# Five order tables of an eight-layer transformer kernel rewritten, with every instruction kept

## The chip, the cores and the metric

The kernel runs on all 8 cores of one Trainium2 chip, one row of the batch of 8 on each core; the cores exchange nothing. The time is that of the slowest core for one execution, in microseconds of the device (us). Each core has a matmul engine (PE, TensorE), a vector engine (DVE), a scalar engine (ACT), a general engine (POOL, GpSimd) and SyncE (SP), which here only issues loads. Each engine runs its instructions strictly in the order in which the program wrote them, and waits on semaphores for what the others make.

## The reference

Four layers, each a kind of attention to a context and a feed-forward part, every one behind a layer norm and added to x (128 x 512 on a core, float32):

```python
x = x + autocorrelation(ln(x), ctx, ctx)                       # L0: FFT correlation, top 9 lags, softmax
x = x + ln(x) @ round_to_8_bits(weight).T + bias               # L0
x = x + attention(ln(x), ctx, Wq, bq, Wkv, bkv, Wo, bo)        # L1: 32 query heads, 8 key heads of 128
x = x + base(ln(x)) + gated_low_rank_experts(ln(x))            # L1: 8 experts of rank 16
x = x + group_norm(...)                                        # L2
x = x + unpermute(gelu(permute(ln(x)) @ up) @ down)            # L2: 16 groups of 32
x = x + causal_rotary_attention(ln(x), ctx, Wq, Wk, Wv, Wd)    # L3
h = silu(ln(x) @ nf4(w1).T) * (ln(x) @ nf4(w2).T)              # L3: hidden size 1376
x = x + h @ nf4(w3).T
```

`nf4(w)` divides each block of 64 weights by its largest magnitude, replaces each by the nearest of 16 fixed numbers and multiplies back. This is computed on the chip from the float32 weights. It depends on no activation, so it can be done at any time before the last layer.

## The kernel before

The 128 rows of x lie on the 128 partitions. The work of each engine is written as several threads (Python generators), and a table of text says how they are put together into the engine's one queue:

- `c`, the chain: the norms and layers above, each step behind the one before it. Eight norms; attention runs over 8 key heads with 4 query heads each.
- `s`, the code steps: the NF4 decoding in 17 tiles of up to 128 x 1024. For a tile DVE finds each block's largest magnitude and its inverse (L1198 to L1202), POOL multiplies (L504), ACT makes one sign per level (L924, called a sign below; the first one of a tile is L941), DVE adds each sign into a sum (L1217, called a sum below), POOL makes four of the levels as clipped slopes (L533, L542, L547), which DVE adds once (L1221) and then scales (L1228).
- `k`, keys and values: matmuls with the context, their copies, and for the last attention their rotation (L1080 to L1082 on DVE, `krot`).
- `w`, the maximum of the 8-bit weights (L1171, L1174) and its scale (L1177, `w8_scale`) with the small matmul between them that spreads it over the partitions.
- `t`, turning of decoded codes on PE and ACT's copy of them; `n`, POOL's multiplication of a tile; `p`, the first sign of a tile.
- on SP: `i` first loads, `k`, `q`, `o` the key, query and output weights (each into a ring of two slots, so the load of a third waits for the matmul that used the first), `l` the loads of the experts' layer.

The first loads of the codes' tiles are issued on ACT (L811), the rest of the loads on SP (L396). `in_turn` reads such a table: a letter is a thread, the number says how many of its steps come next.

```python
def in_turn(order, **threads):
    ...
    for turn in order.split():
        for _ in range(int(turn[1:])):
            said[turn[0]] = next(threads[turn[0]], "over")
```

In the startup, the correlation on ACT first scales the key bias `bk` once the four bias loads are there (L822; the load of `bo` comes last), then copies the context's spectra (L825); DVE multiplies them with the query's spectra (L996), PE makes the correlation from that. Later PE makes the weights' spectra in four groups, and DVE multiplies each (L1028).

Of the kernel before, what the change touches and what calls it, by code (L numbers as in the profile page):

```python
# [181 lines left out]
def turned_before(n):  # L182
# [3 lines left out]


SYNC_ORDER = (
    "i12 k5 o2 i1 o1 k1 q3 k1 q1 k1 q1 l2 q1 l2 k1 l2 o1 i2 l1 k1 q1 i2 l1 k1 i1 l1 q1 l1 o1 l1 q1 l1 o2 l6 q1 l3 o1 l4 o1 k1 l4 k1 q1 o1 k4 q1 o1 q2 o1 q2 "
    "o1 q1 o4 "  # L190
)
TENSOR_ORDER = (
    "c3 k3 w2 c1 w1 c2 k2 c2 k1 c2 t1 c2 k1 c3 t1 k1 c6 t1 c1 k1 c1 t1 c6 t1 c2 t1 c2 t1 c4 t1 c5 t1 k1 c3 t1 c4 k1 t1 k1 t1 c3 t1 c1 k1 c3 t1 c1 k1 c2 t1 "
    "c1 k1 c1 t1 c3 t2 k1 c4 t1 c1 t1 k1 c20 t1 c10 t1 c3 t1 c1 t4 c1 t1 c1 t1 c1 t1 c1 t2 c2 t2 c1 "
)
SCALAR_ORDER = (
# [5 lines left out]
)  # L202
VECTOR_ORDER = (
# [4 lines left out]
)  # L208
GPSIMD_ORDER = (
    "n2 c1 s11 n1 s1 c2 s3 c2 s8 n1 s3 c1 s3 n1 s11 n1 s11 n1 s11 n1 s9 k2 s4 n1 s5 c2 s2 k1 s2 k1 s4 n1 s1 c3 k1 s4 c1 n1 s7 k1 s4 c1 s2 n1 s3 c1 k1 s6 c1 "  # L210
    "s5 c1 n1 s6 c1 s4 k1 s2 n1 c1 s6 c1 s2 n1 s5 c1 s7 k1 n1 c1 s11 n1 s1 c1 s12 n1 s12 "
)


# [1095 lines left out]
```

## Time and profile before

| | us |
|---|---|
| median of 3 runs (lowest to highest) | 416.35 (416.2 to 417.28) |
| the profiled execution | 416.52 |
| its span on the slowest core, core 7 | 414.7 |
| spans of the eight cores | 409.9 to 414.7 |

| engine | busy us | share of the span |
|---|---|---|
| DVE | 351.6 | 85% |
| POOL | 312.5 | 75% |
| PE | 311.8 | 75% |
| ACT | 298.0 | 72% |

A busy time is the sum of what the engine's instructions took, in one execution, on core 7. The span runs from the core's first instruction to its last. A bracket behind a row of a timeline is the idle time of the engine just before it, and what ended it.

### The profile page before, as it was taken

Reading aid. Unit: us, or ns where it says so; the run is one execution under the profiler, and the core shown is the slowest. Engines: PE = TensorE matmul, PEld = TensorE weight load, DVE = VectorE, ACT = ScalarE, POOL = GpSimd, SP = SyncE. Lnnn points to the kernel's source line nnn. Section 1 sums busy time; section 2 is a strip of 40 time slices with the busy share of each in tenths; the row PEclk is TensorE's granted clock in tenths of the full one; section 3 lists DMA queues with packets and bytes.
Section 4 is the critical chain, followed back from the end, with each engine's and each line's share of the span. In section 5 each row is a group of like instructions: output and inputs, shape, how many; then the busy total and the mean of one; then the engine's idle time right before and its main releaser. Section 6 shows DMA issues by size and latency. Waiting matters only on the chain. (4 is left out here: it accounts for less than half of the span.)

```text
span 414.7 us, 5387 instructions; the slowest of 8 cores (409.9 to 414.7 us)
## 1 busy us (share of the span) xinstructions
PE 311.8 (75%) x1696; PEld 233.0 (56%) x1696; DVE 351.6 (85%) x473; ACT 298.0 (72%) x531; POOL 312.5 (75%) x248
## 2 busy tenths in 40 slices
PE   0769769799879897494637649499788696979966
PEld 0354559768637563362337518497555373459955
DVE  2396998879789888998899897999999989899883
ACT  0632488998999997957317874698889688977940
POOL 0954469969996999988454967889797989859960
PEclk9988979999889989889566987979999999879989
DMA  7957644688970957361110212712656404100000
GB/s 190 255 164 253 189 167 157 212 295 247 340 283 3 209 195 229 116 240 51 51 51 2 57 45 73 282 48 91 219 194 247 136 17 176 62 2 2 0 0 27
DMA packets 16796, 57.82 MB, mean 139 GB/s; under 512 B 4992, under 2 KB 6528, under 8 KB 12416
## 3 DMA queue, kind: packets, MB, share of 16 engines
q1 hardware_dynamic: 14320, 48.89, 35.8%
q10 hardware_dynamic: 2448, 8.59, 6.6%
q8 instruction: 14, 0.23, 0.2%
q14 instruction: 14, 0.11, 0.1%
HBM read 57.21 MB, written 0.26 MB: 139 GB/s over the span
## 5 line engine op out<-in xcount | busy, mean ns | idle before, releaser
L1217 DVE SCALAR_TENSOR_TENSOR ps<-sign,ps 128x1024 f32<-128x1024 bf16 (+1 forms) x170 | 201.9, 1188 | 17.5 <-ACT ps L941 5.0
L924 ACT ACTIVATE sign<-v,shift 128x1024 bf16<-128x1024 f32 (+1 forms) x170 | 183.6, 1124 | 6.1 <-DVE ps L1217 3.6
L547 POOL TENSOR_TENSOR pooled<-pooled,slope 128x1024 f32<-128x1024 f32 (+1 forms) x51 | 116.1, 2277 | 3.4
L533 POOL TENSOR_SCALAR slope<-v 128x1024 f32<-128x1024 f32 (+1 forms) x68 | 69.0, 1014 | 6.4 <-POOL pooled L547 1.9
L564 PE MATMUL ps<-xnT,q_ring 128*128 128x128 f32 x512 | 67.8, 297 | 1.4 <-ACT xnT L817 1.4
L564 PEld LDWEIGHTS ps<-xnT,q_ring 128*128 128x128 f32 x512 | 66.5, 214 | 2.2 <-ACT xnT L817 2.2
L564 PE MATMUL ps<-o_ring,oT 128*128 128x512 f32 x128 | 59.5, 609 | 1.0 <-ACT oT L868 0.8
L504 POOL TENSOR_TENSOR v<-v,inv 128x1024 f32<-128x1024 f32 (+1 forms) x17 | 31.3, 1839 | 35.5 <-DVE inv L1202 35.4
L542 POOL TENSOR_SCALAR slope<-slope 128x1024 f32<-128x1024 f32 (+1 forms) x51 | 51.4, 1009 | 2.9
L564 PEld LDWEIGHTS ps<-o_ring,oT 128*128 128x128 f32 x128 | 23.6, 195 | 26.1 <-issue 24.1
L564 PE MATMUL ps<-ctxT,kv_ring 128*128 128x128 f32 x128 | 19.3, 298 | 9.2 <-DVE krot L1082 5.3
L862 ACT ACTIVATE prob<-prob,recip 128x128 f32<-128x128 f32 x64 | 20.7, 417 | 6.0 <-DVE recip L1059 6.0
L845 ACT ACTIVATE prob<-ps,negmax 128x128 f32<-128x128 f32 x64 | 22.7, 377 | 3.3 <-DVE negmax L1044 3.2
L564 PEld LDWEIGHTS ps<-ctxT,kv_ring 128*128 128x128 f32 x128 | 17.4, 209 | 12.4 <-issue 11.6
L941 ACT ACTIVATE ps<-v,shift 128x1024 f32<-128x1024 f32 (+1 forms) x17 | 18.7, 1100 | 6.3 <-DVE region L1228 3.2
L564 PE MATMUL ps<-xnT,w12T 128*128 128x128 f32 x176 | 21.9, 289 | 0.6 <-DVE o_ring L1234 0.5
L564 PEld LDWEIGHTS ps<-xnT,w12T 128*128 128x128 f32 x176 | 21.5, 205 | 1.2 <-issue 0.7
L1221 DVE TENSOR_TENSOR ps<-ps,pooled 128x1024 f32<-128x1024 f32 (+1 forms) x17 | 20.3, 1192 | 1.5
L1198 DVE TENSOR_REDUCE absmax<-v 128x16 f32<-128x1024 f32 (+1 forms) x17 | 20.0, 1176 | 1.4 <-DVE region L1228 0.4
L817 ACT COPY xnT<-ps 128x512 f32<-128x512 f32 x6 | 3.5, 586 | 23.7 <-PE ps L573 23.6
L564 PE MATMUL ps<-region 128*128 128x128 f32 (+1 forms) x64 | 16.3, 422 | 4.6 <-DVE region L996 2.7
L564 PE MATMUL ps<-probT,w12T 128*128 128x512 f32 x16 | 10.0, 714 | 11.5 <-ACT probT L857 11.5
(178 smaller groups left out, 499.5 us busy)
## 6 DMA issues: line engine op xcount, KB each, us to landing
o_ring<-in_o SPq DMA_DIRECT2D x16, 1024.0 KB, 6.6
q_ring<-in_q SPq DMA_DIRECT2D x16, 1024.0 KB, 6.9
kv_ring<-in_kv SPq DMA_DIRECT2D x16, 512.0 KB, 6.1
v<-in_gates ACTq DMA_DIRECT2D x11, 512.0 KB, 5.2
v<-in_downs ACTq DMA_DIRECT2D x4, 512.0 KB, 3.7
region<-in_w SPq DMA_DIRECT2D x1, 1024.0 KB, 11.9
region<-in_wb SPq DMA_DIRECT2D x1, 1024.0 KB, 6.6
v<-in_downs ACTq DMA_DIRECT2D x2, 352.0 KB, 4.5
```

What stands on the lines that cost most here:

```text
L504: pool.tensor_tensor(blocks(tile_v(n)), blocks(tile_v(n)), across(inv, n), ALU.mult).then_inc(s_scaled, 1)
L533: pool.tensor_scalar(tile_slope(n, j % 2), v_n, factor * STEEP, -at * STEEP, ALU.mult, ALU.add).then_inc(s_pool_step, 1)
L542: pool.tensor_scalar(t if j else sum_n, t, low + rise, low, ALU.min, ALU.max).then_inc(s_pool_step, 1)
L547: pool.tensor_tensor(sum_n, sum_n, tile_slope(n, j % 2), ALU.add).then_inc(s_pooled if j == levels - 1 else s_pool_step, 1)
L564: return pe.matmul(o, l, r, start=first, stop=last)
L845: i = act.activation(prob[:, G % 2, h], scores(G)[:, chunk(h)], ACT.Exp, bias=negmax[:, h:h + 1], accum_out=sums[:, h:h + 1])
L862: i = act.activation(prob[:, G % 2, h], prob[:, G % 2, h], ACT.Copy, scale=recip[:, h:h + 1])
L924: act.activation(tile_sign(n, k), tile_v(n), ACT.Sign, bias=shift[:, SIGNED[k + 1]:SIGNED[k + 1] + 1], scale=shifts[SIGNED[k + 1]][0]).the ...
L941: act.activation(tile_sum(n), tile_v(n), ACT.Sign, bias=shift[:, k:k + 1], scale=shifts[k][0]).then_inc(s_first, 1)
L1198: dve.tensor_reduce(a, blocks(tile_v(n)), AX.X, ALU.max, apply_absolute_value=True)
L1217: dve.scalar_tensor_tensor(tile_sum(n), tile_sign(n, k), half_rise(SIGNED[k + 1]), tile_sum(n), ALU.mult, ALU.add).then_inc(s_step, 1)
L1221: dve.tensor_tensor(tile_sum(n), tile_sum(n), pooled_part(n), ALU.add).then_inc(s_added_pool, 1)
```

## The change

Only the five tables are other ones. They hold the same threads with the same numbers of steps, so every engine has the same instructions and every load is still made; only which thread comes next differs. The head of the tables of ACT and DVE, before and after:

```diff
 SCALAR_ORDER = (
-    "s3 c2 p2 s1 k2 c1 s2 c1 s1 k1 s1 k1 c1 k1 s7 k1 c1 s3 p1 c1 t1 s3 c3 s3 k1 c1 s2 c2 p1 c1 k1 s1 c1 s1 c1 s1 c1 s1 c1 t1 s1 c1 s2 c1 t1 s1 c1 s3 c2 p1 "
...
+    "s1 c1 s2 c2 s1 p2 c1 s3 k2 s5 k1 s1 c1 s3 k2 c1 s1 p1 s2 k1 c1 s1 k1 s3 t1 c2 s1 c1 s1 t1 c1 p1 k1 c1 s2 c1 s3 t1 k1 c1 s1 c1 s2 c2 t1 s1 c1 s1 p1 t1 "
...
 VECTOR_ORDER = (
-    "c1 s2 c3 w2 c2 w1 s1 w1 c1 w1 s1 w1 s1 c2 s1 c1 w1 s4 c2 s1 c1 s8 c1 s1 c1 s4 c1 s2 c1 s2 c1 s5 c1 s5 c1 s4 c1 s2 c1 s5 c1 s5 k2 c1 s6 c1 s2 c1 s6 c1 "
...
+    "c2 s2 c2 w2 c2 s1 w1 s3 w1 c1 w1 s1 c1 w1 c1 s1 c1 w1 s4 c2 s1 c1 s9 c1 s4 c1 s1 c1 s4 c1 s6 c1 s3 k2 s3 c1 s1 c1 s6 c1 s4 c1 s3 c1 s2 c1 s5 c1 s4 c2 "
...
```

The line numbers of the changed kernel are one lower than those of before from here on, since its SP table is a line shorter.

The start of ACT's queue, before. `v` is the ring of code tiles, `region` here holds the spectra:

```order
L811 DMA v<-in_gates 128x1024 x3
L924 ACT_TABLE_LOAD
L924 ACTIVATE sign<-v,shift 128x1024
L822 ACTIVATE bk<-bk 128x8
L825 COPY region<-ps 128x2048
L941 ACTIVATE ps<-v,shift 128x1024
L924 ACTIVATE sign<-v,shift 128x1024
```

and after:

```order
L810 DMA v<-in_gates 128x1024
L821 ACT_TABLE_LOAD
L821 ACTIVATE bk<-bk 128x8
L810 DMA v<-in_gates 128x1024 x2
L923 ACTIVATE sign<-v,shift 128x1024
L824 COPY region<-ps 128x2048
L828 ACTIVATE ps<-ps,neg 128x128 x4
L923 ACTIVATE sign<-v,shift 128x1024
```

The scaling of `bk` moved ahead of two of the three loads of code tiles and of the first sign; these now stand between it and the copy of the spectra.

PE in the middle of the startup, before: keys, the maximum of the 8-bit weights (L624), the lags' weights turned (L573), the maximum spread over the partitions (`wmax_all,ones`), then the weights' spectra and, as the second half of the same row, the products with them:

```order
L564 MATMUL ps<-ctxT,kv_ring 128x128 x4
L564 MATMUL ps<-kv_ring,ctxT 128x128 x4
L624 MATMUL ps<-ident,wmax 1x128
L573 MATMUL ps<-ident,region 128x128 x4
L564 MATMUL ps<-wmax_all,ones 128x1
L564 MATMUL ps<-region 128x512 x8
```

and after:

```order
L563 MATMUL ps<-ctxT,kv_ring 128x128 x4
L563 MATMUL ps<-kv_ring,ctxT 128x128 x4
L572 MATMUL ps<-ident,region 128x128 x4
L563 MATMUL ps<-region 128x512 x4
L563 MATMUL ps<-wmax_all,ones 128x1
L563 MATMUL ps<-region 128x512 x4
```

The spreading matmul moved behind the four spectra, and L624 ahead of the keys. DVE at the same place, before, from the scale of the second code tile to the x sum of the correlation (L1031):

```order
L1198 TENSOR_REDUCE absmax<-v 128x16
L1200 TENSOR_SCALAR inv<-absmax 128x16
L1202 RECIPROCAL inv<-inv 128x16
L1177 TENSOR_SCALAR w_scale<-ps 128x1
L1028 TENSOR_TENSOR region<-ps,region 128x512 x4
L1180 RECIPROCAL w_inv<-w_scale 128x1
L1182 TENSOR_SCALAR region<-region,w_inv 128x2048
L1217 SCALAR_TENSOR_TENSOR ps<-sign,ps 128x1024
L1185 TENSOR_SCALAR region<-region 128x2048
L1217 SCALAR_TENSOR_TENSOR ps<-sign,ps 128x1024
L1031 TENSOR_TENSOR x<-ps,x 128x512
```

and after:

```order
L1173 TENSOR_REDUCE wmax_all<-ps 1x1
L1216 SCALAR_TENSOR_TENSOR ps<-sign,ps 128x1024 x3
L1176 TENSOR_SCALAR w_scale<-ps 128x1
L1027 TENSOR_TENSOR region<-ps,region 128x512 x4
L1179 RECIPROCAL w_inv<-w_scale 128x1
L1181 TENSOR_SCALAR region<-region,w_inv 128x2048
L1216 SCALAR_TENSOR_TENSOR ps<-sign,ps 128x1024
L1030 TENSOR_TENSOR x<-ps,x 128x512
L1184 TENSOR_SCALAR region<-region 128x2048
```

Three sums moved ahead of `w_scale` and the four products, and one 8-bit step (L1184) behind the x sum. DVE behind attention 0, before, from the x sum to the next norm's `xn`:

```order
L1065 TENSOR_TENSOR x<-ps,x 128x512
L1087 TENSOR_SCALAR thr_b<-thr_b 128x1
L1217 SCALAR_TENSOR_TENSOR ps<-sign,ps 128x1024
L978 BN_STATS stats<-x 128x6
L980 BN_AGGR mean_var<-stats 128x2
L1080 TENSOR_TENSOR krot<-ps,cosk 128x128
L1081 TENSOR_TENSOR krot<-ps,sink 64x128
L1082 TENSOR_TENSOR krot<-ps,sink 64x128
L1217 SCALAR_TENSOR_TENSOR ps<-sign,ps 128x1024 x3
L983 TENSOR_SCALAR xn<-x,mean_var,rstd 128x512
```

and after:

```order
L1064 TENSOR_TENSOR x<-ps,x 128x512
L1086 TENSOR_SCALAR thr_b<-thr_b 128x1
L977 BN_STATS stats<-x 128x6
L979 BN_AGGR mean_var<-stats 128x2
L1216 SCALAR_TENSOR_TENSOR ps<-sign,ps 128x1024
L982 TENSOR_SCALAR xn<-x,mean_var,rstd 128x512
L1216 SCALAR_TENSOR_TENSOR ps<-sign,ps 128x1024 x2
L1079 TENSOR_TENSOR krot<-ps,cosk 128x128
```

Three sums and the rotation of a key no longer stand between the x sum and `xn`.

On SP the loads of the two first query weights, of the first output weight and of the cosines now follow the second key weight directly; before, two more key weights, both first output weights and the 8-bit bias stood ahead of the query weights, and a fifth key weight too.

## Rows read from the trace of the kernel before

**Rows 1.** windows by stage; columns: window, its length, each engine's busy us and instructions

```profile
core 7: us, PE busy (x) PEld busy (x) DVE busy (x) ACT busy (x) POOL busy (x), PEclk, DMA share, GB/s
54.65:110.59 55.94, 46.40 (x307) 39.56 (x308) 47.41 (x51) 51.42 (x114) 47.53 (x36) 0.92 0.66 219
110.59:172.31 61.72, 51.99 (x255) 35.08 (x253) 53.92 (x61) 56.89 (x113) 53.55 (x38) 0.94 0.56 176
172.31:245.79 73.48, 42.57 (x225) 31.50 (x225) 66.92 (x114) 46.37 (x59) 50.33 (x46) 0.78 0.26 86
245.79:364.99 119.20, 96.53 (x508) 69.29 (x508) 108.63 (x128) 92.44 (x182) 102.52 (x77) 0.90 0.38 135
364.99:414.70 49.71, 39.97 (x260) 35.77 (x260) 39.15 (x42) 31.09 (x40) 32.11 (x27) 0.90 0.02 6
```

**Rows 2.** waits of DVE: what waited, for what; us in total, times, longest

```profile
DVE ps L1217 <- ACT ps L941: 5.0, 4, 2.4
...
DVE x L1240 <- PE ps L564: 4.8, 1, 4.8
...
DVE region L1028 <- PE ps L564: 2.9, 4, 1.7
...
DVE wmax L1171 <- DMA region<-in_w: 1.1, 1, 1.1
```

**Rows 3.** DVE's timeline in the startup

```profile
17.92 1.22 DVE L996 TENSOR_TENSOR region<-ps,region 128x1024 f32<-128x1024 f32 x1 [3.77 <-ACT region L825]
...
35.18 0.69 DVE L1028 TENSOR_TENSOR region<-ps,region 128x512 f32<-128x512 f32 x1 [1.66 <-PE ps L564]
...
38.49 0.69 DVE L1028 TENSOR_TENSOR region<-ps,region 128x512 f32<-128x512 f32 x1 [0.17 <-PE ps L564]
...
48.69 5.22 DVE L1217 SCALAR_TENSOR_TENSOR ps<-sign,ps 128x1024 f32<-128x1024 bf16 x4
...
54.65 0.69 DVE L978 BATCH_NORM_STATS2 stats<-x 128x6 f32<-128x512 f32 x1
```

**Rows 4.** costliest groups of instructions: the signs on ACT

```profile
L924 ACT ACTIVATE sign<-v,shift 128x1024 bf16<-128x1024 f32 (+1 forms) x170 | 183.6, 1124 | 6.1 <-DVE ps L1217 3.6
```

**Rows 5.** DVE's timeline behind attention 0

```profile
172.31 0.69 DVE L1065 TENSOR_TENSOR x<-ps,x 128x512 f32<-128x512 f32 x1
...
175.15 0.29 DVE L1080 TENSOR_TENSOR krot<-ps,cosk 128x128 f32<-128x128 f32 x1
...
179.88 0.54 DVE L983 TENSOR_SCALAR xn<-x,mean_var,rstd 128x512 f32<-128x512 f32 x1
```

**Rows 6.** ACT's timeline at the start: start, us, line, operation

```profile
9.64 1.03 ACTq L811 DMA_DIRECT2D v<-in_gates  x2
...
15.85 0.21 ACT L822 ACTIVATE bk<-bk 128x8 f32<-128x8 f32 x1 [1.72 <-DMA bo<-in_bo]
15.97 1.85 ACT L825 COPY region<-ps 128x2048 f32<-128x2048 f32 x1
```

**Rows 7.** DMA issues: KB each, median us from issue to landing

```profile
bo<-in_bo SPq DMA_DIRECT2D x1, 256.0 KB, 8.0
...
bk<-in_bk SPq DMA_DIRECT2D x1, 4.0 KB, 5.8
```

**Rows 8.** DVE's timeline in attention 0, first and last of seven waits

```profile
71.34 0.18 DVE L1059 RECIPROCAL recip<-sums 128x4 f32<-128x4 f32 x1 [1.03 <-ACT prob L845]
...
156.37 0.29 DVE L1080 TENSOR_TENSOR krot<-ps,cosk 128x128 f32<-128x128 f32 x1 [1.48 <-ACT vv L881]
```

**Rows 9.** POOL's timeline behind attention 0

```profile
178.65 0.23 POOL L466 TENSOR_SCALAR var<-mean_var 128x1 f32<-128x1 f32 x1 [0.17 <-issue]
```

**Rows 10.** DVE's timeline at the start of attention 1

```profile
255.69 0.69 DVE L1053 TENSOR_TENSOR rot_a<-ps,cosT 128x512 f32<-128x512 f32 x1 [2.08 <-PE ps L564]
```

**Rows 11.** DVE's timeline in the tail

```profile
394.49 1.90 DVE L1217 SCALAR_TENSOR_TENSOR ps<-sign,ps 128x704 f32<-128x704 bf16 x2 [0.99 <-ACT ps L941]
...
396.30 0.68 DVE L1234 TENSOR_TENSOR o_ring<-ps,o_ring 128x512 f32<-128x512 f32 x1
```

More of the change, by code:

```diff
@@ L188 @@
 SYNC_ORDER = (
-    "i12 k5 o2 i1 o1 k1 q3 k1 q1 k1 q1 l2 q1 l2 k1 l2 o1 i2 l1 k1 q1 i2 l1 k1 i1 l1 q1 l1 o1 l1 q1 l1 o2 l6 q1 l3 o1 l4 o1 k1 l4 k1 q1 o1 k4 q1 o1 q2 o1 q2 "
-    "o1 q1 o4 "
+    "i12 k3 i1 q3 o2 i1 k5 i2 q1 k1 l2 q1 l1 q1 l2 i1 l2 i1 k1 l1 q1 k1 l1 o1 l2 q1 o1 l4 o1 l3 q1 l3 o1 l1 o1 k1 l4 q1 l2 o2 l1 k4 q1 o1 k1 q3 o2 q2 o2 q1 "
+    "o3 "
 )
 TENSOR_ORDER = (
-    "c3 k3 w2 c1 w1 c2 k2 c2 k1 c2 t1 c2 k1 c3 t1 k1 c6 t1 c1 k1 c1 t1 c6 t1 c2 t1 c2 t1 c4 t1 c5 t1 k1 c3 t1 c4 k1 t1 k1 t1 c3 t1 c1 k1 c3 t1 c1 k1 c2 t1 "
-    "c1 k1 c1 t1 c3 t2 k1 c4 t1 c1 t1 k1 c20 t1 c10 t1 c3 t1 c1 t4 c1 t1 c1 t1 c1 t1 c1 t2 c2 t2 c1 "
+    "c3 w2 k2 c2 w1 c1 k2 c2 k1 c1 k1 c1 k1 c1 t1 c1 k1 t1 c2 k1 c1 t1 c4 t1 c1 t1 c3 t1 c7 t1 c3 t1 c2 k1 c3 t1 c7 t1 c3 t1 c1 k1 c1 t1 c3 k1 c1 t1 c1 k1 "
+    "c1 t1 c4 k1 t1 c1 t1 c1 k1 c2 k1 t1 c2 t1 k1 c2 t1 c3 t1 c11 t1 c10 t1 c4 t1 c3 t1 c2 t1 c2 t3 c2 t1 c1 t1 c1 t2 c2 t2 c1 "
 )
 SCALAR_ORDER = (
[5 rows of a table removed]
[5 rows of a table added]
 )
 VECTOR_ORDER = (
[4 rows of a table removed]
[3 rows of a table added]
 )
 GPSIMD_ORDER = (
-    "n2 c1 s11 n1 s1 c2 s3 c2 s8 n1 s3 c1 s3 n1 s11 n1 s11 n1 s11 n1 s9 k2 s4 n1 s5 c2 s2 k1 s2 k1 s4 n1 s1 c3 k1 s4 c1 n1 s7 k1 s4 c1 s2 n1 s3 c1 k1 s6 c1 "
-    "s5 c1 n1 s6 c1 s4 k1 s2 n1 c1 s6 c1 s2 n1 s5 c1 s7 k1 n1 c1 s11 n1 s1 c1 s12 n1 s12 "
+    "c1 n2 s9 n1 s6 c2 s3 c2 s2 n1 s4 c1 s9 n1 s9 n1 s11 n1 s13 n1 s12 n1 s5 k2 s1 c1 s5 n1 s1 c1 k1 s5 c2 s1 k1 c1 s2 c1 n1 s1 k1 s8 k1 s2 c1 n1 s1 k1 s3 "
+    "c1 k1 s5 c1 n1 s2 c1 s8 c1 s2 n1 s3 c1 s3 k1 s3 c1 s2 n1 s3 c1 s2 c1 s9 n1 s9 n1 c1 s5 n1 s19 "
 )
```

13 rows, old and new, of tables (SCALAR_ORDER, VECTOR_ORDER) are left out of this document.

## The prediction

> **What bounds the kernel now.** I read the page first, for the share of each engine, then the windows by stage, then the chain of waits of DVE, and the timelines only where a term needed them. The profiled core's span is 414.7 us and its execution took 416.52 us, so 1.8 us lie outside the span; the median of the runs shown is 416.35 us, 0.17 us under the profiled one. All sums below are made against 416.5 us.
>
> The windows cut the span at five steps of the chain that every layer must pass: the statistics of the norm ahead of attention 0 (54.65), a key point in the middle of attention 0 (110.59), the sum that adds attention 0 to x (172.31), the last norm before attention 1 (245.79), and the sum that adds attention 1 (364.99) [rows 1]. The reader should see that no stage has the same second limit. DVE is the busiest engine everywhere after the startup, but in attention 0 ACT is as full: 51.42 of 55.94 us and 56.89 of 61.72 us, so it has only 4.5 + 4.8 = 9.3 us of idle time there, and DVE has 8.5 + 7.8 = 16.3 us [rows 1]. In the experts' stage ACT is busy 46.37 of 73.48 us and DVE 66.92 us [rows 1]: there DVE alone is scarce. This difference carries the forecast, because the change shifts work between these two stages.
>
> The waits of DVE show what it lacks: once attention runs, ScalarE's results or matmuls, and hardly ever a load; the one load shown is that of the 8-bit weights, 1.1 us [rows 2]. So better times for loads cannot pay by loads that come sooner; they can only pay by the order of the work.
>
> **The change part by part.** Every instruction of before is still there. What differs is how many code steps (sums, signs, pooled rises, scales: the NF4 decoding, which has no place of its own) stand ahead of each step of the chain. I counted them in the two orders and priced them: a sum on DVE takes 5.22/4 = 1.3 us in a row of four [rows 3], a sign on ACT 1.1 us [rows 4], a rotated key 3 x 0.29 = 0.9 us [rows 5].
>
> *Startup, to 54.65.* On ACT two loads and a sign are now behind the scaling of `bk` and ahead of the 1.85 us copy of the spectra. The copy starts at 15.97 now, right behind `bk`, which waits for the last bias load [rows 6]. The two issues took 1.03 us [rows 6] and a sign takes 1.1 us [rows 4], so with the bias landing where it does the copy, and DVE's first complex product behind it (17.92 [rows 3]), come 2.1 us later. But in the trace that bias load took 8.0 us [rows 7] while the two gate loads, 1 MB issued from 9.64 on [rows 6], ran beside it; now they are issued only after it has landed. With the 5.8 us of the key bias, issued shortly ahead of it [rows 7], it would land about 2.2 us sooner and the copy would start as before. The bounds of this edit are therefore 0 and 2.1 us; I take 0.7, nearer to no loss, since what held a 256 KB load up for 8.0 us is mostly what ran beside it. The Trainium skill, "DMA: Bandwidth & Descriptors", section "Issuing engines are not separate DMA queues", says that loads issued by different engines run on the same 16 DMA engines and interleave; by that rule ACT's gate loads did take bandwidth from SP's bias and this edit would cost about nothing, where the landing time of the row alone makes it 2.1 us.
>
> The second edit of the startup is on PE and DVE. The tiny matmul that spreads the weights' maximum moves behind the four groups of weight spectra, and its reader `w_scale` stands on DVE ahead of the four products L1028. These ran from 35.18 to 38.49 as the spectra came [rows 3]; now all four wait until the last spectrum is done, about 38.5, and DVE puts three sums (3.9 us) into the gap. From 38.6 the four products take 4 x 0.7 = 2.8 us and end at 41.4 instead of 39.2, but the next 8-bit steps that stood between them and the x sum have partly moved behind it. Counted to 54.65, DVE has two more sums to do (2.6 us) and loses less time waiting: its four waits for the spectra, 2.9 us in all [rows 2], become one of about 1.3 us. That is 2.6 - 1.6 = +1.0 us. If the spectra start later by the 2.1 us above, all of it shifts. Central value for the startup: 0.7 + 1.0 + 0.3 for the spectra behind a late copy = **+2.0 us**, bounds +1.0 and +4.0.
>
> *Attention 0, 54.65 to 172.31.* Ahead of the sum at 172.31 DVE has four more sums than before, two of them already counted: +2.6 us. ACT, ahead of its last head output, has three more signs, a first sign and a copy of turned codes; of these one sign is ahead of the stage's start, and a key's two small copies fall into it instead: 2 x 1.1 + 1.1 + 0.6 + 0.6 = 4.5 us, at the pace of the rows about 4.1. In the first half ten sums more than before stand ahead of the middle, in the second half six fewer. Unhidden, ACT's load gives +4.1. In the other direction, half of DVE's waits in this stage (seven of 0.8 to 2.4 us between 71.34 and 156.37, 10.0 us in all [rows 8]) may be filled by the sums: -5 + 2.6 = -2.4. Between -2.4 and +4.1 I take **+0.8**, the middle: ACT's 9.3 us idle can take in part of the load.
>
> *Experts and permuted FFN, 172.31 to 245.79.* Five sums and a key's rotation that stood here are gone, 6.5 + 0.9 = 7.4 us. Not all comes off, since the chain here has waits of its own. Behind the x sum, four sums and a rotation stand ahead of `xn` (172.31 to 179.88 [rows 5]), and POOL takes the variance up only at 178.65 [rows 9], behind code steps. Now one sum stands there and the rotation follows later: 3 x 1.3 + 0.9 = 4.8 us less, of which 0.3 return as a hand-over from POOL that nothing covers, **-4.5**. This needs POOL to be free at that moment. In its new order 7.9 us of code steps stand between the scaled tile and the variance; that tile waits for a scale on DVE which now stands four sums (5.2 us) further ahead of the x sum, so POOL is through at about the time the statistics come. Without that cover up to 4 us come back: the upper bound below. Two sums leave the group norm (-2.6), of which 1.1 us return as a wait for POOL's root: **-1.5**. Ahead of the sum that ends the permuted FFN there is one more sum, and a sign that waits for a 6 us matmul run: **+1.6**; a scale step in place of a sum makes **+0.6**, and -0.2 is left in the expert gate. Together **-4.0**, bounds -5.5 and 0.
>
> *Attention 1, to 364.99.* One sum and one rotation come here, 1.3 + 0.9 = 2.2 us. A quarter of the 2.08 us for which DVE stands idle ahead of the first rotation [rows 10] I count as filled: **+1.7**, bounds 0 (all of it filled) and +3.
>
> *Tail.* The hidden product (0.68 us) moves into the wait of 0.99 us for ScalarE [rows 11]: **-0.6**. The last 4.8 us, a wait for matmuls [rows 2], stay.
>
> On SP the queries' first two weights go out right behind the first keys and the second output weight much later. Each wait of a matmul for such a load was over before it counted, so I put both at nothing; what hides them is the ring of two slots, a whole head group of time.
>
> Sum: 2.0 + 0.8 - 4.0 + 1.7 - 0.6 = -0.1, so 416.4 us, or **416.3 us** on the scale of the median: no change that can be measured. The measurement of this kernel tells about 0.3% (1.25 us) from nothing.
>
> **The rivals.** *Faster.* The bias load does land sooner, so the copy is not late (startup +1.0), and the sums moved into attention 0 do fill DVE's waits (-2.4), with attention 1 at +1.2: 1.0 - 2.4 - 4.0 + 1.2 - 0.6 = -4.8, about 411.7 us. For it speaks that DVE idles 16.3 us in attention 0, against it that ACT, which has to feed each sum a sign, has only 9.3. *Slower.* ACT sets the pace of attention 0: every sign moved ahead of the head outputs lengthens it, +4.1 instead of +0.8, with the rest as it is: about 419.7 us. It decides from the point at which ACT's idle time in 54.65 to 172.31 cannot fall below some 8 us of the 9.3; for it speaks that ACT waits there for row maxima and sums that the chain makes, which more signs don't make sooner; against it that one half of the stage gets lighter on DVE. *The order changes nothing at all* since DVE's busy sum stays: that gives 416.5, inside my forecast, by another way: each stage would then keep its length.
>
> **How the numbers follow.** My forecast, gains and losses within 2 us of each other (414.3 to 418.3), gets 0.43; the faster rival 0.30, the slower 0.24, and 0.03 is left for what I have not thought of, on the slow side. The terms' bounds add to -7.5 and +11 if all fell alike; taken as independent they give about 3.5 us either way for eight in ten and, with the two rivals' times, 411.5 to 420.5. Of the forecast's own stretch, 0.25 of it lies over 0.3% faster and 0.15 over 0.3% slower: faster 0.30 + 0.11 = 0.41, same 0.26, slower 0.24 + 0.06 + 0.03 = 0.33.
>
> **What the changed profile would show.** DVE's first complex product at 18.6, not 20.0, if the loads made room. The four products together at about 38.6 to 41.4. The norm behind attention 0 3 us after the x sum instead of 7.6. The x sum of attention 0 at 175, if slower is right 178, if faster is right 171 to 172. ACT over 95% busy in attention 0. The last norm before attention 1 near 244.6 (245.79 + 2.0 + 0.8 - 4.0). Wrong I would be if a load came late after all, on the second key or the moved output weights, or if the granted clock of PE fell over longer stretches than before.

## The result: faster by 1.1%, and the profile after

The changed kernel took 412.76 us (median of 4 runs, 411.05 to 413.71), the kernel before 416.81 us beside it: a ratio of 0.9893, 95% interval 0.9848 to 0.9938. I had forecast 416.3 us, no change that can be measured, in a range of 411.5 to 420.5. The time lies in the range, but on the side of the faster rival. The same tables once more, in a later series (below), gave 410.01 us and a ratio of 0.9823 (0.9792 to 0.9854); that time lies 1.5 us below the range. The two differ by the clock granted to PE: 0.82 to 0.84 on the eight cores in the first profile, 0.85 to 0.92 in the second.

The stage lengths below are read from the trace at the steps at which the windows of before were cut [rows 1], both halves of attention 0 in one, the last stage up to the last sum into x; each is the median of the eight cores. The column of terms is my prediction's.

| stage, us | before | after | again | again minus before | my term |
|---|---|---|---|---|---|
| startup, to the norm's statistics | 52.85 | 53.50 | 51.98 | -0.9 | +2.0 |
| attention 0 | 117.59 | 119.02 | 118.29 | +0.7 | +0.8 |
| experts, permuted FFN | 73.64 | 69.09 | 69.10 | -4.5 | -4.0 |
| attention 1 | 118.29 | 116.17 | 116.20 | -2.1 | +1.7 |
| tail, to the last sum | 47.54 | 48.44 | 47.14 | -0.4 | -0.6 |

The two columns of after agree to 0.03 us in the third and fourth stage. In the others the first profile is 0.7 to 1.5 us longer; the lower clock is the difference that the traces show.

Not every row of the table is clear of the spread. In the startup the eight cores of one profile lie 3 to 4 us apart (50.67 to 54.65 in the profile before). The medians of the profiles with after's startup, over all runs below, are 51.75 to 53.50 us; a hybrid with before's startup has 52.38. So the startup is about unchanged. The tail has 47.14 us in a hybrid with before's tables there as well, so -0.4 is no difference either. The gain stands in the third and fourth stage.

The windows of the profile after, on its slowest core, core 1, by the same stages (columns as in [rows 1]):

```profile
core 1: us, PE busy (x) PEld busy (x) DVE busy (x) ACT busy (x) POOL busy (x), PEclk, DMA share, GB/s
0.00:53.80 53.80, 32.88 (x114) 20.82 (x115) 36.13 (x83) 23.16 (x30) 32.66 (x29) 0.87 0.67 207
53.80:173.94 120.14, 107.86 (x589) 80.04 (x588) 104.83 (x113) 110.90 (x229) 107.61 (x78) 0.86 0.65 200
173.94:243.62 69.68, 45.52 (x231) 34.27 (x229) 61.54 (x106) 39.04 (x50) 47.44 (x43) 0.71 0.27 89
243.62:360.32 116.70, 101.40 (x514) 73.79 (x515) 108.96 (x132) 96.37 (x186) 93.88 (x72) 0.85 0.38 138
```

The reader should set DVE's column beside [rows 1]. In the third stage 5.4 us of work are gone from it (66.92 to 61.54). In attention 0 it has 3.5 us more (47.41 + 53.92 = 101.33 to 104.83). In attention 1 it has the same to 0.3 us, although one sum and one rotated key more stand there, and its idle time falls from 10.6 to 7.7 us.

The start of ACT and of DVE after, on core 1, to be read beside [rows 3] and [rows 6], which are core 7's; first ACT's timeline, then the DMA issue, then DVE's timeline:

```profile
14.28 0.21 ACT L821 ACTIVATE bk<-bk 128x8 f32<-128x8 f32 x1 [11.82 <-DMA bo<-in_bo]
14.28 1.15 ACTq L810 DMA_DIRECT2D v<-in_gates  x2
15.54 1.15 ACT L923 ACTIVATE sign<-v,shift 128x1024 bf16<-128x1024 f32 x1 [1.05 <-issue]
16.59 1.85 ACT L824 COPY region<-ps 128x2048 f32<-128x2048 f32 x1
```

```profile
bo<-in_bo SPq DMA_DIRECT2D x1, 256.0 KB, 6.4
```

```profile
18.55 1.22 DVE L995 TENSOR_TENSOR region<-ps,region 128x1024 f32<-128x1024 f32 x1 [7.73 <-ACT region L824]
...
32.08 3.87 DVE L1216 SCALAR_TENSOR_TENSOR ps<-sign,ps 128x1024 f32<-128x1024 bf16 x3
35.92 0.16 DVE L1176 TENSOR_SCALAR w_scale<-ps 128x1 f32<-128x1 f32 x1
36.00 2.48 DVE L1027 TENSOR_TENSOR region<-ps,region 128x512 f32<-128x512 f32 x4
```

On this core the bias took 6.4 us to land instead of 8.0 [rows 7], so the key bias is scaled at 14.28 and not at 15.85, and the two loads and the sign behind it push the copy only from 15.97 to 16.59. Core 7 before was the latest of its eight in the startup, so these rows overstate both effects: the medians of the eight cores are 6.9 us to land before, 6.0 after and 6.3 in the repeat, and the copy starts at 15.3, 15.2 and 15.5. The four products stand in one run, here with no idle time ahead of them, from 36.0: not from 38.6 as I had worked out. PE's timeline says why, on this core:

```profile
26.70 2.01 PE L563 MATMUL ps<-ctxT,kv_ring 128*128 128x128 f32 x8
28.50 1.91 PE L563 MATMUL ps<-kv_ring,ctxT 128*128 128x128 f32 x8
30.46 0.74 PE L572 MATMUL ps<-ident,region 128*128 128x128 f32 x4
31.88 3.70 PE L563 MATMUL ps<-region 128*128 128x512 f32 x8 [0.68 <-ACT region L832]
35.51 0.38 PE L563 MATMUL ps<-wmax_all,ones 1*128 1x1 f32 x2
```

The keys' matmuls run up to the spectra. Before, PE stood idle for 3.65 us ahead of the lags' weights, which come just before the spectra:

```profile
31.77 0.63 PE L573 MATMUL ps<-ident,region 128*128 128x128 f32 x4 [3.65 <-DVE region L1024]
```

Two windows over the spectra alone, of before (the first) and of after:

```profile
33.07:38.49 5.42, 5.42 (x9) 2.45 (x10) 2.46 (x7) 2.46 (x4) 4.21 (x2) 0.69 1.00 317
```

```profile
31.88:35.58 3.70, 3.70 (x9) 1.51 (x9) 3.49 (x5) 3.70 (x6) 3.48 (x2) 1.00 0.55 206
```

The same matmuls took 5.42 us at a granted clock of 0.69 before, behind an idle stretch of PE, and 3.70 us at 1.00 now, behind the keys. The other cores show the same direction and not the same size. Before, the spectra took 5.2 to 6.7 us on the eight cores. In this profile they took 3.7 us on core 1, 4.5 on six cores and 6.4 on core 0, which ran them at 0.57 behind the same keys; in the repeat 3.7 on six cores and 4.5 on two. Ahead of `w_scale` DVE waited not at all on core 1, but 0.8 to 1.2 us on six cores and 3.0 on core 0; in the repeat 0 to 0.8. So the products end at 37.4 before, 38.0 after and 36.9 in the repeat (medians).

DVE and POOL behind attention 0, to be read beside [rows 5] and [rows 9]:

```profile
173.94 0.69 DVE L1064 TENSOR_TENSOR x<-ps,x 128x512 f32<-128x512 f32 x1
...
175.63 1.23 DVE L1216 SCALAR_TENSOR_TENSOR ps<-sign,ps 128x1024 f32<-128x1024 bf16 x1
176.77 1.37 DVE L982 TENSOR_SCALAR xn<-x,mean_var,rstd 128x512 f32<-128x512 f32 x1
```

```profile
175.80 0.22 POOL L465 TENSOR_SCALAR var<-mean_var 128x1 f32<-128x1 f32 x1 [1.34 <-DVE mean_var L979]
```

From the x sum to `xn` it is 2.8 us instead of 7.6, and it is POOL that waits, 1.34 us, for DVE's statistics: the cover that this term needed is there. These two distances are the same on all eight cores of either kernel.

### The profile page after: what moved, and what is told of

Read it like the earlier page. It is cut to its first block, busy times and chain, and to the rows that moved or that the text cites. A ratio compares the mean times of both kernels' runs of the same rounds, so it can differ in the third digit from the quotient of the medians.

```text
span 411.4 us, 5387 instructions; the slowest of 8 cores (404.6 to 411.4 us)
## 1 busy us (share of the span) xinstructions
PE 331.3 (81%) x1696; PEld 248.4 (60%) x1696; DVE 350.5 (85%) x473; ACT 299.7 (73%) x531; POOL 314.9 (77%) x248
## 4 chain that ended last, share of the span: by engine, by line
DVE 23%; PE 23%; ACT 10%; issue 8%; POOL 7%; DMA 3%; DVEq 1%; ACTq 0%; POOLq 0%; SPq 0%
PE ps L563 21%; DVE ps L1216 11%; ACT sign L923 5%; DMA o_ring<-in_o 3%; POOL pooled L546 3%; DVE u L1227 2%; DVE ps L1220 2%; PE ps L572 1%; DVE absmax L1197 1%; POOL slope L541 1%; POOL slope L532 1%; DVE rot_b L1054 1%; DVE rot_b L1053 1%; DVE xn L982 1%; ACT prob L844 1%
## 5 line engine op out<-in xcount | busy, mean ns | idle before, releaser
L563 PE MATMUL ps<-o_ring,oT 128*128 128x512 f32 x128 | 70.1, 699 | 2.0 <-DMA o_ring<-in_o 1.3
L563 PE MATMUL ps<-xnT,q_ring 128*128 128x128 f32 x512 | 68.8, 300 | 0.7 <-ACT xnT L816 0.7
L563 PEld LDWEIGHTS ps<-o_ring,oT 128*128 128x128 f32 x128 | 27.0, 222 | 32.5 <-issue 30.7
L563 PEld LDWEIGHTS ps<-ctxT,kv_ring 128*128 128x128 f32 x128 | 19.4, 227 | 13.4 <-issue 13.3
L563 PE MATMUL ps<-ctxT,kv_ring 128*128 128x128 f32 x128 | 20.8, 316 | 7.9 <-ACT w12T L880 6.1
L563 PE MATMUL ps<-xnT,w12T 128*128 128x128 f32 x176 | 26.4, 326 | 0.7 <-ACT xnT L816 0.7
L563 PEld LDWEIGHTS ps<-xnT,w12T 128*128 128x128 f32 x176 | 26.0, 241 | 1.0 <-ACT xnT L816 1.0
L563 PE MATMUL ps<-kv_ring,ctxT 128*128 128x128 f32 x128 | 20.3, 312 | 0.0
L496 POOL TENSOR_TENSOR qT<-rot_a,rot_b 128x512 f32<-128x512 f32 x8 | 10.2, 1270 | 11.9 <-DVE rot_b L1054 11.8
L563 PEld LDWEIGHTS ps<-kv_ring,ctxT 128*128 128x128 f32 x128 | 19.1, 228 | 0.0
```

What stands on the lines that cost most here:

```text
L563: return pe.matmul(o, l, r, start=first, stop=last)
```

## The experiments

All were timed beside the kernel before; ratios are to its runs. Several are hybrids: the tables of one kernel up to a step of the chain, the other's behind it, on all four computing engines. At the seam the counts of code steps differ, so steps that the first part has done already are left out of the second, and missing ones stand at the seam. SP's whole table is that of the first part.

**Loads alone.** SP's table of before in the changed kernel, and the reverse:

```diff
 SYNC_ORDER = (
-    "i12 k3 i1 q3 o2 i1 k5 i2 q1 k1 l2 q1 l1 q1 l2 i1 l2 i1 k1 l1 q1 k1 l1 o1 l2 q1 o1 l4 o1 l3 q1 l3 o1 l1 o1 k1 l4 q1 l2 o2 l1 k4 q1 o1 k1 q3 o2 q2 o2 q1 "
+    "i12 k5 o2 i1 o1 k1 q3 k1 q1 k1 q1 l2 q1 l2 k1 l2 o1 i2 l1 k1 q1 i2 l1 k1 i1 l1 q1 l1 o1 l1 q1 l1 o2 l6 q1 l3 o1 l4 o1 k1 l4 k1 q1 o1 k4 q1 o1 q2 o1 q2 "
...
```

> The changed kernel with the SP table of before: only the issue order of the loads goes back. Theory (the gain is made by where the code steps stand, and no load sets a wait): the time of the changed kernel stays, about 412.8 us, within 1 us. Rival (the gain is made by loads that come in better time): the gain goes back, about 416.8 us.

> The kernel before with the SP table of after, nothing else. Theory (order of the code steps): about 416.8 us, as before. Rival (loads): about 412.8 us.

Measured: 442.06 us (ratio 1.0614, 1.0587 to 1.0641) and 429.43 us (1.0310, 1.0288 to 1.0332). Both expectations missed by far: neither "no load sets a wait" nor "the loads make the gain" is right. The waits for loads, first of the changed kernel with the old SP table, then of the old kernel with the new one (what waited, for what; us in total, times, longest):

```profile
DVE ident_bf L1071 <- DMA mask<-in_mask: 12.9, 1, 12.9
...
PE ps L563 <- DMA kv_ring<-in_kv: 10.4, 2, 7.7
...
POOL x L474 <- DMA region<-in_bias: 9.3, 1, 9.3
```

```profile
PE ps L564 <- DMA o_ring<-in_o: 11.1, 2, 5.6
...
PE ps L564 <- DMA q_ring<-in_q: 4.1, 1, 4.1
```

With the wrong SP table a load stands on SP behind one that waits for a matmul of the other order, and comes when its user has long been waiting. All of the loss lies in the startup and attention 0, 143.34 and 128.22 us in attention 0; behind it the changed kernel with the old SP table has 69.09 and 116.19 us in the experts' stage and attention 1, the changed kernel's own; the kernel before with the new SP table has 72.79 and 118.64 us there, close to its own. So loads are no source of the gain there, but the SP table is not free: it has to go with the others.

**Shift or order, at the end of attention 0.** Both hybrids, DVE's table at the seam (the bar), the one kernel's own steps and what stands there now; the tables are cut to the last six steps ahead of the bar and the next dozen:

```diff
 VECTOR_ORDER, after up to attention 0, before behind it
-s5 c1 | c2 s1 c1 s2 k1 s5 c2
+s5 c1 | c2 k1 c1 s6 k1 s1 c2
 VECTOR_ORDER, before up to attention 0, after behind it
-s5 c1 | c1 s1 c1 k1 s3 c1 s6
+s5 c1 | s4 c2 s1 c1 s2 k1 s3
```

> The four engines' tables of after up to the sum that ends attention 0, those of before behind it; the four sums, two signs and four slopes that after has done more by then are left out of the first that follow. Theory (the shift pays: code steps done in attention 0 come off the experts' stage): startup and attention 0 +2.1 us, experts' stage about -4, the rest as before: about 415 us. Rival (the order inside the later stages makes the gain): about 418 us, since only the loss of the first two stages is there.

> The tables of before up to the sum that ends attention 0, those of after behind it; the four sums that are then missing stand right at the seam. Theory (the shift pays): the experts' stage gets its four sums back (+5.2), so of its -4.5 us nothing is left; attention 1 keeps its -2.1 and the tail its +0.9: about 416.3 us. Rival (the order inside the later stages): about 411 us.

The first took 414.76 us (0.9949, 0.9931 to 0.9968), as the theory had it, though not by its parts: startup and attention 0 took 170.1 us, no longer than before's 170.4, and the experts' stage gained 2.6 us instead of 4. That stage is 71.03 us: with before's order there and only the four sums done ahead, 1.8 to 2.6 of the 4.5 us are there (before's tables took 73.64 us, and 72.79 with the other SP table), and the order inside the stage makes the rest. Its attention 1 takes 118.77 us, as before. The second took 426.39 us (1.0241, 1.0210 to 1.0272) and answers neither way, since its seam made a new wait: the four slopes stand on POOL ahead of the variance, and DVE's timeline has

```profile
184.75 1.37 DVE L983 TENSOR_SCALAR xn<-x,mean_var,rstd 128x512 f32<-128x512 f32 x1 [4.71 <-POOL rstd L468]
```

13.1 us behind the x sum at 171.63. It shows the price of a missing cover, 4.7 us at this seam, where I had said up to 4; waits of 3.5 and 4.5 us for matmuls follow, and the stage takes 86.70 us in all. Its attention 1 is still 115.84 us.

**The clock, attention 1, ACT's start and one late load.** Four kernels side by side. The second is a hybrid at the last norm ahead of attention 1; the third and fourth change one place:

```diff
 SCALAR_ORDER, ACT's start
-    "s1 c1 s2 c2 s1 p2 c1 s3 k2 s5 k1 s1 c1 s
+    "s3 c3 s1 p2 c1 s3 k2 s5 k1 s1 c1 s3 k2 c
 SYNC_ORDER, one swap
-l2 q1 o1 l4
+l2 o1 q1 l4
```

> The changed kernel once more, unchanged, beside the three others, to see whether its low granted clock (0.82 to 0.84 in its profiled execution, against 0.89 to 0.90 before) belongs to the order or to that execution. If it belongs to the order: 412.8 us and a clock near 0.83 again. If to the execution: the last stage shortens from 48.4 to about 47.3 us, and the time comes to 410 to 411.5 us.

> The tables of after up to the last norm before attention 1, those of before behind it, with SP's of after. Theory (attention 1 gains by its own order, whatever came before it): that stage is back at 118.3 us, 2.1 above the changed kernel, so about 2 us slower than the changed kernel beside it. Rival (attention 1 gains because the stages before it left it in another state, with signs and slopes done ahead): it stays at about 116.2, and the time that of the changed kernel.

> The changed kernel with the start of ACT's queue as before: the two loads of code tiles and the first sign ahead of the key bias. By the landing time of the row (the bias lands no sooner without the loads beside it) the copy of the spectra comes about 2 us sooner and the norm behind it too. By my own term (the bias lands sooner once the loads are behind it) the copy starts within 0.7 us of where it does now and the time is the same.

> The changed kernel with one swap on SP: the third output weight is issued ahead of a query weight whose issue waits for a matmul at 106.7 us. Theory (PE's 1.35 us wait for that load at 120.1 us is passed on to the head outputs): attention 0 gets 0.5 to 1.3 us shorter. Rival (ACT sets the pace of attention 0 and covers the wait): no change.

The changed kernel again: 410.01 us, its last stage 47.14 us; the low clock did not belong to the order. It belonged to the first series, all four executions of which show 0.78 to 0.87. Granted clock and span of two of the repeat's cores:

```profile
core 0: 406.6 us, clock 0.858
...
core 5: 405.7 us, clock 0.916
```

The hybrid: 417.32 us (1.0006, 0.9989 to 1.0024), 7.3 us above the changed kernel, where I had expected 2. Its attention 1 takes 119.35 us: from its first rotation on its steps keep to those of before with a shift of 0.9 to 1.4 us, of which 0.6 is the norm's `xn`, at 2.00 us where before has 1.37. Some 4 us are the seam's: a sum, a rotated key and two signs stand there ahead of the norm's `xn`, and the stage before is 73.04 us. What counts is that attention 1 follows its own tables, whatever came before: 119.35 us here, and 115.84 us in the hybrid with the stages the other way round.

ACT's start as before: 409.82 us (0.9844, 0.9800 to 0.9889), against 410.01 us beside it: no difference. The startup is 51.75 against 51.98 us, and the copy starts at 15.1 against 15.5 (medians). My term for this edit (0.7, bounds 0 and 2.1) was of the right kind, and a little too large. The swap on SP: 410.30 us (0.9840, 0.9809 to 0.9871), no difference, and attention 0 keeps its 118.3 us. But this swap answers neither way. PE's wait for that load,

```profile
120.14 4.46 PE L563 MATMUL ps<-o_ring,oT 128*128 128x512 f32 x8 [1.35 <-DMA o_ring<-in_o]
```

in the profile after, stands on core 1 alone; the other seven cores of that profile and all eight of the repeat have no such wait. So there was nothing to remove. Core 1's attention 0 is 120.14 us, the other seven cores' 117.8 to 119.0, which speaks for the wait being passed on where it comes; no run shows it.

**Where in attention 1, and by which engine.** A hybrid at its middle, and POOL's order of before from the norm ahead of it on:

```diff
 VECTOR_ORDER, after up to the fifth key head of attention 1, before behind it
-c1 s1 k1 s3 | c1 s1 c1 s4 c1 s1 c1 s2
+c1 s1 k1 s3 | c1 s3 c1 s2 c1 s4 c1 s1
 GPSIMD_ORDER, from the last norm ahead of attention 1 on
-s3 k1 s2 | c1 n1 s1 k1 s3 c1 k1 s5
+s3 k1 s2 | c1 n1 c1 k1 s6 c1 s3
```

> The tables of after up to the middle of attention 1 (the row maximum of its fifth key head), those of before behind it; at that seam DVE's counts of code steps agree in both. Theory (attention 1 gains along its whole length): from the middle on the stage has the steps of before, so about 1.8 us of its 2.1 are lost, and the stage takes 118 us. Rival (all of it is made at the start of the stage, where DVE stood idle for 2.1 us ahead of the first rotation): it stays at 116.2 to 116.5 us.

> The changed kernel with POOL's order of before from the last norm ahead of attention 1 on; the five slopes that POOL has then done already are left out of the first that follow. Theory (attention 1 gains because DVE waits less, and POOL's order has little to do with it): the stage stays within 0.5 us of 116.2. Rival (it gains because POOL, with fewer slopes ahead, turns the rotated queries sooner and no longer slows DVE's instructions beside it): the stage loses 1 us or more of its 2.1.

The first took 410.39 us (0.9850, 0.9829 to 0.9871), its attention 1 116.74 us, inside the 115.84 to 116.77 us of the six profiles that have after's tables through the whole stage. So before's tables in the second half keep the gain; the rival of the two was nearer by its time. It is not right in that all is made at the start: at the row maximum of the fifth head, counted from the stage's start, the hybrid is only 0.4 us ahead of before and the changed kernel 0.3 (medians). The hybrid makes another 1.1 us between the row maxima of the sixth and seventh heads. DVE's instructions are the same there in both, but before waits 0.7 to 1.2 us for matmuls ahead of the seventh and the hybrid does not (three cores of each). What the first half's tables had done for PE by then was not taken apart. The second took 419.84 us (1.0073, 1.0059 to 1.0087); attention 1 grew to 126.69 us, far beyond both expectations. DVE's timeline, ACT's, and POOL's:

```profile
257.94 0.29 DVE L1079 TENSOR_TENSOR krot<-ps,cosk 128x128 f32<-128x128 f32 x1 [6.08 <-ACT vv L880]
```

```profile
257.64 0.27 ACT L880 COPY vv<-ps 128x128 f32<-128x128 f32 x1 [7.71 <-POOL pooled L546]
```

```profile
268.11 1.27 POOL L496 TENSOR_TENSOR qT<-rot_a,rot_b 128x512 f32<-128x512 f32 x1 [6.39 <-DVE rot_b L1054]
```

POOL's table of before takes up keys and slopes in an order in which the other engines no longer offer them: ACT waits 7.7 us for POOL's slopes, DVE 6 us for ACT, and POOL behind it for DVE. This run says how dear a mismatch is; whether POOL's lighter load helps in attention 1 it does not say.

## Why the prediction was right and where it was wrong

The range held the time, and the forecast of no change did not: it was 1.1% faster, by the repeat 1.8%. That the range held is partly luck, since the first series ran at the lower clock and the repeat lies below the range. By its own steps, with the repeat's lengths:

*Attention 0, +0.8.* Measured +0.7 us. DVE's work there rose from 101.4 to 104.7 us and ACT's from 108.2 to 110.6 (medians of the cores), where I had counted 2.6 and 4.1 more. ACT's idle time fell from 9.4 to 7.7 us, so neither rival was right here: of ACT's 2.3 us more, 1.7 went into its idle time. It was busy 93% of the stage, not the over 95% that I had named. The +0.8 was the middle of two bounds and not built from parts; that it met the size is partly luck.

*Experts and permuted FFN, -4.0.* Measured -4.5 us. The largest part, -4.5 at the norm behind attention 0, came as 7.6 to 2.8 us, -4.8. What was left of the terms (group norm -1.5, permuted FFN +1.6, scale +0.6, gate -0.2) made +0.5 and measures +0.3 as one sum; 0.8 us of it is `xn` itself, which takes 1.37 instead of 0.54 us [rows 5] and which no term had. The four are not shown one by one.

*Startup, +2.0.* This step failed: measured -0.9 us, and about nothing beside the spread of the profiles, under the lower bound of +1.0 in any case. Its first part, 0.7 us for a later copy of the spectra, is nothing on the medians (15.3 before, 15.2 and 15.5 after). The second, "now all four wait until the last spectrum is done, about 38.5", took the spectra's 5.4 us from a row of one core that belonged to a clock of 0.69. With the keys' matmuls moved directly ahead of them they took 3.7 to 4.5 us on all cores but one. So the four products ended 0.6 us later than before in the first profile and 0.5 us sooner in the repeat (medians), where I had worked out 2.2 us later. The Trainium skill, "TensorE: Matmul & The Clock Gate", section "What's actually happening", says that throttled is the default and activity releases it. Core 7 before and core 1 after agree, with 0.69 behind an idle stretch and 1.00 behind the keys, while core 0 after had 0.57 behind the keys. I had the moved keys in the order rows and did not price them. The third part, two sums at 2.6 us, was too dear as well: DVE's busy time in the startup rose by 1.1 us. The two sums took 2.4 us, but one `xn` became 0.9 us shorter.

*Attention 1, +1.7.* This step failed by its sign: measured -2.1 us. It took the two moved steps at their full price (2.2 us) and let a quarter of one wait be filled. In fact DVE's busy time rose by 0.2 us (108.5 to 108.7) and its idle time fell from 9.8 to 7.5. The start of the stage, DVE's timeline after, then POOL's:

```profile
243.62 0.45 DVE L982 TENSOR_SCALAR xn<-x,mean_var,rstd 128x512 f32<-128x512 f32 x1
...
251.25 0.69 DVE L1052 TENSOR_TENSOR rot_a<-ps,cosT 128x512 f32<-128x512 f32 x1
```

```profile
243.78 2.05 POOL L503 TENSOR_TENSOR v<-v,inv 128x1024 f32<-128x1024 f32 x1 [0.65 <-DVE inv L1201]
```

and before, DVE's `xn` and what POOL ran beside it:

```profile
245.78 1.37 DVE L983 TENSOR_SCALAR xn<-x,mean_var,rstd 128x512 f32<-128x512 f32 x1
```

```profile
245.83 1.04 POOL L533 TENSOR_SCALAR slope<-v 128x1024 f32<-128x1024 f32 x1
```

`xn` takes 0.45 instead of 1.37 us, on all eight cores. On core 1 the query's matmuls behind it take 5.66 us where core 7 before had 6.65, and the first rotation comes 7.6 us after `xn` instead of 9.9 [rows 10], with no wait where there were 2.08 us. But these two cores are the extremes: the medians of the eight are 9.2 before and 8.3 after, and the wait ahead of the rotation is 1.4 and 0.7 us. So the start of the stage gains 0.85 us, which is about what `xn`, on which the query's matmuls wait, is shorter. Its length goes with what POOL ran beside it, in all twelve traces: it took 0.45 to 0.55 us where POOL stood idle when it began, 1.37 (once 1.06) where one of POOL's slopes ran then or began within 0.1 us, and 2.00 where POOL was already multiplying a tile. No run changed POOL's steps alone at this place. Over the stage DVE's waits for matmuls shrank from 1.6 to 0.7 us ahead of rotations and from 1.0 us to none ahead of row maxima (medians), which paid for the sum and the key. My term had only the wait ahead of the first rotation, a quarter of it, read on one of the four cores on which it was 2 us, while it was 0.6 to 0.7 on the others. The hybrids show that the gain belongs to the stage's own tables.

*Tail, -0.6.* Measured -0.4 us in the repeat and +0.9 in the first profile. The wait of 0.99 us [rows 11] is 0.39 after; but others of 0.2 to 0.8 us came up, and a hybrid with before's tables in the tail has 47.14 us too, so I count this term as not shown.

The sum of the terms was -0.1 us; what was missed is 2 to 3 us in the startup and 3.8 us in attention 1, both on the side of too little gain. The faster rival named the right time for a partly wrong reason: it had the startup cheap, but its main gain in attention 0, which did not come. What I said of loads, that they can't pay, holds behind attention 0 (69.09 and 116.19 us with the old SP table); ahead of its end the mixed kernels lose too much to say. That they cost nothing wherever they stand, which the SP paragraph takes for granted, is refuted by the mixed kernels, 12 us slower than the kernel before and some 30 us slower than the changed one.

## What to carry to other kernels

Count what stands ahead of each step in the new order, but price each piece by the state that the new order puts it in: a matmul run behind another one is not priced by a row in which it followed an idle stretch, and a short vector operation is not priced by a row in which POOL ran beside it. Read a row on all cores before taking it for the order's: the landing of the bias, the wait for the spectra, the wait ahead of the first rotation and PE's wait for the output weight were each larger or smaller on the core that was read than on most others. When hand-made orders of several queues are changed together, a stage's length belongs to its own set of tables and hardly to the stages before; a hybrid at a stage's end shows which one gains, as long as the seam's surplus steps are kept away from the norm. Do not exchange one queue's whole order, or its later part, alone; a few steps moved at one place of ACT's and of SP's table cost nothing here.

## What the runs showed that I had not expected

How exactly an order fixes a stage: over runs with different loads and clocks the experts' stage took 68.9 to 69.3 us in the seven kernels that have after's tables through it, and attention 1 116.17 and 116.20 us in both profiles of the changed kernel, 115.8 to 116.8 us in the six with after's tables through it.

One engine's table out of step costs far more than the whole change gains: 10.5 us in attention 1 for POOL's, some 25 us in attention 0 for SP's.

A small DVE operation can take many times its usual time. The 128x4 operation behind the top eight (L1003) took 1.72 us on core 7 before and 0.17 us on core 1 after, where the same line is L1002:

```profile
23.82 1.72 DVE L1003 TENSOR_SCALAR neg<-top 128x4 f32<-128x4 f32 x1
```

```profile
24.06 0.17 DVE L1002 TENSOR_SCALAR neg<-top 128x4 f32<-128x4 f32 x1
```

This is not the order's doing as such, since before's other seven cores have 0.17 to 0.87 us. POOL's row on core 7 before is

```profile
23.17 2.35 POOL L547 TENSOR_TENSOR pooled<-pooled,slope 128x1024 f32<-128x1024 f32 x1
```

which ends at 25.52, and the operation ends at 25.54. Over the twelve traces with eight cores each it took 0.17 us in all 26 cases in which POOL ran nothing when it began. In the other 70 it ended 0.02 to 0.16 us after the POOL instruction that was running. So by these rows it waits for that instruction to end, and the profile counts the wait as busy time.
